# Normalized transposed x built by VectorE for the last projection group, with four smaller moves in the feed-forward part

## The diff under test

Five things are changed.

1. For group 3, x is also passed transposed (`xT`), and its pieces are loaded straight into `pr_xf` during jobs 3 to 10 of group 2. Rows of x are still loaded and their statistics taken; mean and reciprocal deviation are stored to a small DRAM tensor (`norm_d`), loaded back to all partitions, and VectorE normalizes `pr_xf` by two tensor operations of 128 x (2 x 512) for each of four blocks. TensorE's 32 transposes, ScalarE's eight copies from PSUM and VectorE's eight row normalizations of group 3 go.
2. In the feed-forward part the rows of the last tile are loaded three slots sooner.
3. At the end of a pass's jobs a further score and the pair of masks stand ahead of product 4.
4. The weights of the second pass are split one slot sooner (`HIGH_W_SLOT`), and the last two splits of token sums come two slots later.
5. The last two additions of the last attention tile (`add_x1`) come after the first `choose` of job 0.

```diff
     def plain_high_act(self, act, e, i):
...
+        elif e == 2:
+            act.wait_ge(self.xT_copied, i + 1)
         else:
-            act.wait_ge(self.xT_copied, 8 * (e - 2) + i + 1)
+            act.wait_ge(self.norm_step, 2 * (i // 2 + 1))
...
+    def normalize_block(self, dve, block):
+
+        tile = 2 + block // 2
+        for i in range(2):
+            self.piece_loaded(dve, 3, 2 * block + i)
+        dve.wait_ge(self.x_loaded[tile % 2], 48)
+        x = self.xf[:, block]
+        mean, rstd = [self.norm_of(tile, which).unsqueeze(1).to_broadcast([P, 2, TT]) for which in range(2)]
+        self.nc.vector.tensor_tensor(x, x, mean, ALU.subtract).then_inc(self.norm_step, 1)
+        dve.wait_ge(self.norm_step, 2 * block + 1)
+        self.nc.vector.tensor_tensor(x, x, rstd, ALU.mult).then_inc(self.norm_step, 1)
...
+    def store_norm(self, sp, tile):
+
+        sp.wait_ge(self.rstd_step, self.ROOT_STEPS * (tile + 1))
+        sp.dma_start(self.norm_d[tile - 2].rearrange("k (p r) -> p k r", r=TC), self.norm[:, tile % 2]
+                     ).then_inc(self.norm_stored, 16)
+
+    def load_norm(self, sp, tile):
+        sp.wait_ge(self.norm_stored, 16 * (tile - 1))
+        sp.dma_start(self.x_in[:, tile % 2, 0:2], self.norm_d[tile - 2].partition_broadcast(P)
+                     ).then_inc(self.x_loaded[tile % 2], 16)
...
-        SPLIT_SLOT = [NI + 8, NI + 9, NI + 10, NI + 11]
-        LOAD_W_SLOT, HIGH_W_SLOT = NI + 4, NI + 11
+        SPLIT_SLOT = [NI + 8, NI + 9, NI + 12, NI + 13]
+        LOAD_W_SLOT, HIGH_W_SLOT = NI + 4, NI + 10
...
-                    if p == 0 and slot - 7 in range(TC):
-                        ff.load_x(sp, 3, slot - 7)
+                    if p == 0 and slot - 4 in range(TC):
+                        ff.load_x(sp, 3, slot - 4)
...
                     if at_job in (2, 4):
                         tile = 1 + at_job // 2
+                        pr.copy_mean(dve, tile)
                         pr.invert(dve, tile)
-                        for r in range(TC):
-                            pr.normalize(dve, tile, r)
+                    if at_job in (5, 7, 9, 11):
+                        pr.normalize_block(dve, (at_job - 5) // 2)
...
-                if last_slot:
+                if last_slot and k < SLOTS:
                     at.add_x1(dve, u // GROUPS - 1, 2)
-                    if k > SLOTS:
-                        at.add_x1(dve, u // GROUPS - 1, 3)
...
                     ff.choose(dve, *chosen[0])
+                    if job == 0:
+                        for c in (2, 3):
+                            at.add_x1(dve, NT - 1, c)
...
-                    lat = e in (1, 2)
+                    lat = e == 1
...
                 ff.score(pe, *scores_of_job(last)[2])
+                ff.score(pe, *scores_of_slot(p, 0)[0])
+                ff.masks(pe, 2 * NI * p + 2)
                 ff.p4(pe, last)
-                ff.masks(pe, 2 * NI * p + 2)
                 ff.p3(pe, last)
```

More of the change, by code:

```diff
@@ L87, in inverse_root, with set_identity @@
     dve.wait_ge(done, before + 4)
-def set_identity(nc, pool, ident, ident_set, ident_done):
-    nc.gpsimd.memset(ident[:], 1.0).then_inc(ident_set, 1)
-    pool.wait_ge(ident_set, 1)
+def set_identity(nc, pool, ident, ident_step):
+    nc.gpsimd.memset(ident[:], 1.0).then_inc(ident_step, 1)
+    pool.wait_ge(ident_step, 1)
     nc.gpsimd.affine_select(out=ident[:], in_=ident[:], compare_op=ALU.is_equal, fill=0.0, base=0,
-                            pattern=[[-1, P]], channel_multiplier=1).then_inc(ident_done, 1)
+                            pattern=[[-1, P]], channel_multiplier=1).then_inc(ident_step, 1)
 class Shared:
@@ L101, in __init__ @@
         self.ident = n.at(AT_KEPT, "ident", [P, P])
-        self.ident_set = n.sem("ident_set")
-        self.ident_done = n.sem("ident_done")
+        self.ident_step = n.sem("ident_step")
         self.x1_stored = n.sem("x1_stored")
@@ L321, in invert @@
         inverse_root(self.nc, dve, self.var[:, at], self.std[:, at], self.guess[:, at], self.step[:, at],
-                     self.rstd[:, at], self.rstd_step, self.ROOT_STEPS * tile)
+                     self.rstd_of(tile), self.rstd_step, self.ROOT_STEPS * tile)
     def normalize(self, dve, tile, r):
@@ L429, with __init__ @@
     V_OUT = 4
-    def __init__(self, nc, stack, shared, banks, x, ctxT, w_pairs, wv, q_d, k_d, v_d):
+    def __init__(self, nc, stack, shared, banks, x, xT, ctxT, w_pairs, wv, q_d, k_d, v_d, norm_d):
         n = Names(nc, stack, "pr")
@@ L435, in __init__ @@
         self.x_tiles = x.rearrange("(t r p) d -> t p r d", r=TC, p=P)
+        self.x_runs = x.rearrange("(t p r) d -> t p r d", r=TC, p=P)
+        self.norm_d = norm_d
         self.c_tiles = ctxT.rearrange("(c p) (t n) -> t c p n", p=P, t=NT)
+        self.xT_tiles = xT.rearrange("(c p) (t n) -> t c p n", p=P, t=NT)
         self.low = n.at(0, "even", [P, 4, 2, 2, TT], F32R)
@@ L448, in __init__ @@
         self.norm_buffers(n)
+        self.norm = n.at(AT_KEPT + 3072, "norm", [P, 2, 2, TC])
         self.wv_in = [n.sem(f"wv_in{c}") for c in range(KC)]
@@ L452, in __init__ @@
         self.wv_low = n.sem("wv_low")
-        self.c_loaded = [n.sem(f"c_loaded{i}") for i in range(6)]
+        self.c_loaded = [n.sem(f"c_loaded{i}") for i in range(5)]
         self.x_loaded = [n.sem(f"x_loaded{i}") for i in range(2)]
         self.product_semaphores(n)
+        self.norm_stored = n.sem("norm_stored")
+        self.norm_step = n.sem("norm_step")
         self.first_low = n.sem("first_low")
@@ L483, in piece_bank, with piece_loaded, norm_of @@
         return self.banks[7]
+    def piece_loaded(self, engine, e, i):
+        engine.wait_ge(self.c_loaded[i if i < 2 else 1 + i // 2], (16 if i < 2 else 32) * [1, 2, None, 3][e])
+    def norm_of(self, tile, which):
+        return self.x_in[:, tile % 2, which]
     def bank_v(self, e, v):
@@ L489, in rows_of, with rstd_of @@
         return self.x_in[:, tile % 2]
+    def rstd_of(self, tile):
+        return self.rstd[:, tile % 2] if tile < 2 else self.norm[:, tile % 2, 1]
     def x_ready(self, dve, tile, r):
@@ L501, in blocks_ready, with load_tokens @@
         self.plain_ready(engine, e, pieces)
-    def load_context(self, sp, e, i):
+    def load_tokens(self, sp, e, i):
         self.xf_free(sp, e, i)
         sp.dma_start(self.xf[:, i // 2, i % 2],
-                     self.c_tiles[2 * self.PAIR[e] + i // 4, i % 4]).then_inc(self.c_loaded[i if i < 4 else 2 + i // 2], 16)
+                     (self.xT_tiles if self.KIND[e] else self.c_tiles)[2 * self.PAIR[e] + i // 4, i % 4]).then_inc(self.c_loaded[i if i < 2 else 1 + i // 2], 16)
     def load_x(self, sp, tile):
@@ L512, in load_x @@
             sp.wait_ge(self.xT_done, 4 * (tile - 1))
-        sp.dma_start(self.x_in[:, tile % 2], self.x_tiles[tile]).then_inc(self.x_loaded[tile % 2], 16)
+        sp.dma_start(self.x_in[:, tile % 2], (self.x_tiles if tile < 2 else self.x_runs)[tile]
+                     ).then_inc(self.x_loaded[tile % 2], 16)
[6 more added lines that the diff above has]
+        sp.dma_start(self.x_in[:, tile % 2, 0:2], self.norm_d[tile - 2].partition_broadcast(P)
+                     ).then_inc(self.x_loaded[tile % 2], 16)
     def load_wv(self, queue, c):
@@ L551, in plain_high_act @@
         if self.KIND[e] == 0:
-            act.wait_ge(self.c_loaded[i if i < 4 else 2 + i // 2], (16 if i < 4 else 32) * (e + 1))
+            self.piece_loaded(act, e, i)
+        elif e == 2:
+            act.wait_ge(self.xT_copied, i + 1)
         else:
-            act.wait_ge(self.xT_copied, 8 * (e - 2) + i + 1)
+            act.wait_ge(self.norm_step, 2 * (i // 2 + 1))
         if e >= 2:
@@ L584, in plain_low_dve, with copy_mean @@
                                      ALU.subtract).then_inc(self.first_low, 1)
+    def copy_mean(self, dve, tile):
+        dve.wait_ge(self.meanvar_done, tile + 1)
+        self.nc.vector.tensor_copy(self.norm[:, tile % 2, 0], self.meanvar[:, tile % 2, :, 0])
+    def normalize_block(self, dve, block):
[8 more added lines that the diff above has]
+        self.nc.vector.tensor_tensor(x, x, rstd, ALU.mult).then_inc(self.norm_step, 1)
     def low_wv(self, dve, c):
@@ L907, in times_v @@
         if k == 0:
-            pe.wait_ge(self.project.xT_copied, 16)
+            pe.wait_ge(self.project.xT_copied, 8)
         wait(pe, self.o_low, k)
@@ L1048, in rows_of, with rstd_of @@
         return self.rows[tile]
+    def rstd_of(self, tile):
+        return self.rstd[:, tile % 2]
     def tile_of(self, e, i):
@@ L1069, in load_c1 @@
     def load_c1(self, sp):
-        sp.wait_ge(self.attend.project.xT_done, 16)
+        sp.wait_ge(self.attend.project.norm_step, 8)
         sp.dma_start(self.c1_raw[:], self.c1).then_inc(self.c_in, 16)
@@ L1396, in down, with layer @@
                 last.then_inc(self.acc_done, 1)
-def layer(nc, shared, x, ctxT, w_pairs, wv, wo, c1, c2, w1_pairs, w2, q_d, k_d, v_d, x1_d, h_d, out):
```

(39 more changed lines are left out.)

## What the kernel has to compute

```
latents = layernorm(x)                       # (x - mean) / sqrt(var + eps), by row
q       = latents @ Wq                       # 32 heads of 128
k, v    = [ctx; latents] @ Wk, Wv            # 4 key-value heads, 128 keys for each batch
x1      = x + softmax(q k^T / sqrt(128)) v @ Wo
t       = layernorm(x1)
inter   = t @ c1^T @ c2^T                    # 1792 scores for each token
idx     = argmax of each block of 32 scores  # 56 chosen units for each token
h       = relu(t @ w1[idx])
out     = x1 + h @ w2t[idx]
```

## Baseline

| | |
|---|---|
| time, median of three | 1440.55 us (1439.85 to 1441.56) |
| time of the profiled execution | 1440.71 us |
| span of the profiled execution | 1439.0 us |
| TensorE (PE) busy | 1421.1 us, 99% |
| VectorE (DVE) busy | 909.7 us, 63% |
| ScalarE (ACT) busy | 784.4 us, 55% |
| GpSimd (POOL) busy | 487.1 us, 34% |
| chain that ended last, by engine | PE 94%, DVE 4%, issue 1%, ACT 1% |

### One profiled run, no edit

The page is one execution under the profiler, slowest core; times in us unless marked ns, Lnnn a source line. Parts: engine busy times, 40 slices in busy tenths (PEclk is TensorE's granted clock), DMA queues, the critical chain, the costliest instruction groups (busy, mean ns, idle before and its releaser), DMA issues.

```text
span 1439.0 us, 21795 instructions
## 1 busy us (share of the span) xinstructions
PE 1421.1 (99%) x7046; PEld 1182.5 (82%) x7060; DVE 909.7 (63%) x1658; ACT 784.4 (55%) x2017; POOL 487.1 (34%) x446
## 2 busy tenths in 40 slices
PE   8999999999999999999999999999999999999999
PEld 6888888888888888888888888888887877778777
DVE  7646534524646566667666666677668877787864
ACT  5554455434446566666666666666665433544321
POOL 3572344604333033333333333333334324112230
PEclk9999999999999999999999999999999999999999
DMA  7436434445553555445354545445521769536773
GB/s 261 171 118 212 161 146 176 161 150 187 213 187 120 193 176 163 154 139 175 132 159 136 169 132 169 154 156 181 161 72 61 223 201 281 173 94 186 238 214 102
DMA packets 135151, 239.60 MB, mean 167 GB/s; under 512 B 38784, under 2 KB 55168, under 8 KB 134528
## 3 DMA queue, kind: packets, MB, share of 16 engines
q1 hardware_dynamic: 133888, 232.95, 49.2%
q10 hardware_dynamic: 1152, 5.24, 0.9%
HBM read 157.42 MB, written 73.40 MB: 160 GB/s over the span
## 4 chain that ended last, share of the span: by engine, by line
PE 94%; DVE 4%; issue 1%; ACT 1%; DMA 0%; ACTq 0%; DVEq 0%
PE bank L74 27%; PE bank L76 26%; PE bank L75 26%; PE bank L885 8%; PE bank L897 4%; PE bank L1360 1%; PE bank L1376 1%; PE bank L1334 0%; DVE ff_xf L236 0%; DVE ff_ops L289 0%; PE bank L621 0%; DVE pr_xf L236 0%; DVE pr_stats L293 0%; DVE ff_hid L1286 0%; DMA pr_xf<-ctxT 0%
## 5 line engine op out<-in xcount | busy, mean ns | idle before, releaser
L760 POOL TENSOR_TENSOR at_wo_s<-at_wo_raw,at_wo_s 128x512 fp32r<-128x512 f32 x128 | 165.3, 1291 | 426.9 <-ACT at_wo_s L805 426.9
L788 ACT ACTIVATE at_e<-bank,at_negmax 128x128 f32<-128x128 f32 x512 | 181.2, 366 | 168.4 <-DVE at_negmax L839 168.3
L74 PE MATMUL bank<-at_wo_s,at_o 128*128 128x512 f32 x512 | 221.7, 433 | 0.2 <-DVE at_o L831 0.2
L76 PE MATMUL bank<-at_wo_s,at_o 128*128 128x512 f32 x512 | 201.9, 394 | 0.0
L75 PE MATMUL bank<-at_wo_s,at_o 128*128 128x512 f32 x512 | 200.4, 391 | 0.0
L347 DVE SCALAR_TENSOR_TENSOR pr_qo<-bank,pr_qo 128x512 f32<-128x512 f32 x120 | 82.5, 688 | 175.4 <-PE bank L76 97.0
L268 ACT ACTIVATE pr_qo<-bank 128x512 f32<-128x512 f32 x160 | 95.6, 598 | 172.0 <-PE bank L76 170.8
L74 PE MATMUL bank<-pr_odd,pr_wop 128*128 128x512 f32 x400 | 158.5, 396 | 0.1
L76 PE MATMUL bank<-pr_odd,pr_wop 128*128 128x512 f32 x400 | 156.0, 390 | 0.0
L75 PE MATMUL bank<-pr_odd,pr_wop 128*128 128x512 f32 x400 | 155.8, 389 | 0.0
L831 DVE TENSOR_TENSOR at_o<-bank,at_o 128x512 fp32r<-128x512 f32 x128 | 88.4, 691 | 88.5 <-ACT at_o L779 88.5
(11 more groups left out here) (146 smaller groups left out, 3249.0 us busy)
## 6 DMA issues: line engine op xcount, KB each, us to landing
q_d<-pr_qo SPq DMA_DIRECT2D x64, 512.0 KB, 2.6
at_q<-q_d SPq DMA_DIRECT2D x64, 512.0 KB, 3.5
at_wo_raw<-wo SPq DMA_DIRECT2D x128, 256.0 KB, 2.6
pr_wraw<-w_pairs SPq DMA_DIRECT2D x40, 512.0 KB, 3.4
h_d<-ff_ho SPq DMA_DIRECT2D x28, 512.0 KB, 2.9
ff_hid<-h_d SPq DMA_DIRECT2D x56, 256.0 KB, 3.6
v_d<-pr_vo SPq DMA_DIRECT2D x32, 256.0 KB, 2.0
k_d<-pr_qo SPq DMA_DIRECT2D x16, 512.0 KB, 2.9
```

Source lines behind the costliest of these rows:

```text
L74: nc.tensor.matmul(out, sh, mh, start=start, stop=False, skip_group_check=read_between)
L76: return nc.tensor.matmul(out, sl, mh, start=False, stop=stop, skip_group_check=read_between)
L760: self.nc.gpsimd.tensor_tensor(to[:, 1], self.wo_raw[:, number % 2], to[:, 0], ALU.subtract).then_inc(self.wo_low, 1)
L788: last = self.nc.scalar.activation(self.e[:, i], self.s_ps[:, i * KEYS:(i + 1) * KEYS], ACT.Exp, bias=self.negmax[:, i:i + 1], accum_out=s ...
```

## Forecast, written ahead of the run

TensorE, busy for 99% of the span, was taken to bound the kernel; gains of 3.9 + 1.0 + 0.6 = 5.5 us gave 1435.0 us, with a range of 1431.5 to 1438.5 us.

## On the chip

Change in run time: -0.49%.

The changed kernel takes 1434.45 us (median of 4 runs, 1433.65 to 1435.26); in the same comparison the kernel before took 1440.93 us. The ratio is 0.9951, 95% interval 0.9939 to 0.9963: 6.5 us less, about 0.5%. The profiled execution's span is 1432.3 us, against 1439.0 us before.

A forecast was written before the change was run, and what follows sets the result against it.

The forecast's parts named there:

- A piece of four transposes costs TensorE 0.49 us, eight cost 3.9 us: Group 2's jobs, where group 3's 32 transposes stood: removing them gives TensorE back 0.49 us per piece, 3.9 us in all.
- VectorE's new blocks of 2.5 us and the round trip of the mean do not reach TensorE: Group 2: VectorE's 2.5 us block in every second 9.5 us job, and the mean's trip through DRAM, cost TensorE nothing.
- A score and two masks fill the 0.6 us wait of product 4 in each pass, about 1 us in all: End of each feed-forward pass's jobs: moved work fills product 4's 0.6 us wait for ScalarE's copy of product 7, about 1 us.
- The danger named for the other side: Masks ahead of product 4 wait for their second used row, 2 us per pass; with other VectorE waits, about 1443.5 us.
- Moving two additions and two splits gives back about half of the waits for a choice and for a used row, 0.6 us: Feed-forward part: of VectorE's late 0.8 us for a choice and 0.5 us for a used row, some 0.6 us returns.
- Nothing was counted for the 1.6 us wait ahead of a mask: Feed-forward part: TensorE's 1.6 us wait ahead of a mask was given no gain, its cause not being shown.

## Review

### Why the prediction was right in its sum, and where one of its terms failed

The forecast was 1435.0 us, with 1431.5 to 1438.5; 1434.45 us was measured. Of the gain, 5.5 us were forecast and 6.5 came, and most of what is between them is one term, 0.6 us that measured about 1.5. The main cause of the gain is that TensorE, busy for 99% of the span, no longer makes the 32 transposes of group 3: with transposed x alone the kernel took 1437.11 us against 1440.89 before, 3.8 us less, and with 32 useless transposes put into the changed kernel it took 1438.58 us, 4.1 us more than the changed kernel, 3.85 us of it at the eight places.

- *A piece of four transposes costs TensorE 0.49 us, eight cost 3.9 us.* Right: 3.87 us between the two traces, 3.85 us with the dead transposes. It was read as the distance from one job's start to the next, with and without a piece, and not from the records: each transpose's record is 272 ns long, and 32 of them would be 8.7 us. The Trainium skill, in "TensorE: Matmul & The Clock Gate", Part 4: PE-mode transpose, gives about 275 ns for a 128x128 transpose (bf16) within a kernel; the records here agree in length, but as they overlap with those around them, four in a row between matmuls cost 0.48 us, 0.12 us each.
- *VectorE's new blocks of 2.5 us and the round trip of the mean do not reach TensorE.* Right: TensorE had a matmul in flight for all of the 100 us in which they ran, and the two operations of a block took 1.21 and 1.23 us (medians; one took 1.76), as forecast from an operation of the same shape.
- *A score and two masks fill the 0.6 us wait of product 4 in each pass, about 1 us in all.* Right in kind and a little small: with the old order back, 0.67 us was lost at each of the two places, 1.3 us in all. The loss is a little more than the idle time, 0.58 us at each; product 3's first matmul, which then comes behind the masks, is also longer, 0.58 us in place of 0.40. The danger named for the other side, that the masks would wait for a used row in their new place, did not come: no such wait is in the changed kernel's trace.
- *Moving two additions and two splits gives back about half of the waits for a choice and for a used row, 0.6 us.* This step failed, in both directions. The additions gave nothing that the traces of before, of the changed kernel and of the one with the additions put back can show: the wait for a choice went, 0.8 us, and 1.2 us for the low part of the next weights came in its place. With the additions put back the kernel took 1435.50 us, the first wait stood again and the second was gone, and its trace was about as far from the changed kernel's behind the place (0.30 us) as ahead of it (0.44 us). VectorE is on the chain there from the sums of tokens to the weights, and a change of order in its list leaves the list's length. Whether the move is worth something in other executions stays open: in two further kernels with the additions moved, one with the old splits and one with the old order of the masks, the wait for the weights was 0.6 us in place of 1.2. The splits gave 1.6 us in place of some 0.25 (half of the wait for a used row): with them put back the waits of 0.47 us for a used row and 1.14 us ahead of the second pass's first product were there again. The second of these stood in the profile of before as 1.1 us that ends with "issue", and was not in the sum. It belonged to VectorE, whose list of splits stands ahead of the addition that frees the product's bank: 1.14 us of wait became 0.23 when the splits of weights came a slot sooner and the last split of sums, 1.2 us, behind that addition.
- *Nothing was counted for the 1.6 us wait ahead of a mask.* That was sound: it was 1.6 us before, 0.8 us with transposed x alone, where nothing around it differs, and 1.3 us after. The traces show its cause: this mask needs transposed choices that a DMA transpose brings, which was issued at 1208.71 us in the changed kernel and landed 8.0 us later, and the mask began at 1216.80, 0.09 us behind the landing; before, it landed at 1221.15 us and the mask began at 1221.25. It is 0.3 us of the difference between the two traces, and no experiment ties that to an edit. What the sooner loads of the last rows are worth by themselves was not tried.

The medians of runs with small edits are good to about a microsecond, since the first 40 us alone, which no edit of the feed-forward part touches, differ by up to 1.2 us between the traces; sizes below it are taken here from the traces at the place of the edit.

### What to carry to other kernels

On an engine that hardly ever waits, as TensorE here, the price of an operation is how far it pushes the next one's start, and removing it pays that price back in full as long as the work lands on engines with room: 3.87 us here, where 3.9 were read from the distances. Where another engine's list is what is late, changing its order only moves the wait; a gain comes when work leaves the stretch ahead of the wait, as the splits did. A short wait that ends with "issue" is worth tracing to what it waited for, here an addition that frees a bank and a transfer that lands, before it is left out of the sum.

### What was not expected of the hardware

VectorE's split of weights (L334, two inputs in SBUF) took 2.05 us in the changed kernel where GpSimd's first sum of weights had begun 0.04 us sooner; GpSimd's next sum, begun 0.65 us later, then took 1.98 us where the first took 0.74. In the kernel with the old order of product 4 and the masks the split began first, and the roles changed (timeline of that kernel):

```profile
1111.57 1.48 DVE L334 TENSOR_TENSOR ff_wop<-ff_wraw,ff_wop 128x1280 fp32r<-128x1280 f32 x1
1111.68 1.97 POOL L213 TENSOR_TENSOR ff_wraw<-ff_wraw 128x256 f32<-128x256 f32 x1 [13.05 <-DMA ff_wraw<-w_pairs]
...
1113.11 0.50 PE L74 MATMUL bank<-ff_ops,ff_wop 128*128 128x512 f32 x1 [0.60 <-DVE ff_wop L334]
```

VectorE took 1.48 us, GpSimd 1.97 us, and TensorE's wait for those weights was 0.60 us in place of 1.16. So a shift of 0.15 us between VectorE's split and GpSimd's first sum, which begins when a load lands, goes with about 0.6 us of waiting. The Trainium skill, in "SBUF — State Buffer", "Who interferes with whom", says that a VectorE instruction with two SBUF inputs and a GpSimd instruction that reads SBUF exclude each other and that the order of issue decides who waits; these rows agree, with 0.57 us (2.05 - 1.48) lost by VectorE and 1.24 us (1.98 - 0.74) by GpSimd. In group 2 GpSimd's eight low parts of the tokens went from a mean of 1419 to 2099 ns, at no cost to TensorE. None of them ran beside one of VectorE's new blocks: they now come sooner in a job, while VectorE splits weights. One began at 187.25 us, in the split from 186.42 to 187.90, and ended at 189.05, ahead of the block that began at 189.53; before, one began at 188.97 us, behind the split that ended at 187.99, and took 1.38 us.
